# The shared expert's down products of batches 2 and 3 computed behind the first layer's slots instead of ahead of them

**Profile.** How to read it: one execution, slowest core, us unless ns; L and a number is a source line. 1 busy time by engine, 2 the same in 40 slices (tenths; PEclk the granted TensorE clock), 3 DMA queues, 4 the chain that set the end, 5 groups by cost and what they waited for, 6 DMA issues and landing times.

```text
span 613.1 us, 9682 instructions
## 1 busy us (share of the span) xinstructions
PE 510.7 (83%) x3244; PEld 403.6 (66%) x3244; DVE 453.6 (74%) x987; ACT 337.6 (55%) x622; POOL 377.8 (62%) x306
## 2 busy tenths in 40 slices
PE   8988988999997495379547956899787899999985
PEld 5665666999976254366446645443347699999965
DVE  3445484666736999999989999999759665556684
ACT  4434461444536769565956597689033354545443
POOL 1011105646776789986898799789530677777630
PEclk9989999999999698589857985999879899999997
DMA  4151301663232767354335444544000111112412
GB/s 125 51 190 57 151 0 31 218 221 84 70 67 68 252 218 229 113 189 141 122 111 185 141 148 142 175 135 132 19 19 1 40 48 49 49 47 50 126 33 80
DMA packets 42896, 66.30 MB, mean 108 GB/s; under 512 B 7473, under 2 KB 21366, under 8 KB 42336
## 3 DMA queue, kind: packets, MB, share of 16 engines
q1 hardware_dynamic: 36352, 44.31, 23.2%
q0 software_dynamic: 4768, 9.32, 6.0%
q10 hardware_dynamic: 1728, 12.06, 5.6%
HBM read 57.60 MB, written 8.52 MB: 108 GB/s over the span
## 4 chain that ended last, share of the span: by engine, by line
PE 46%; DVE 20%; issue 14%; POOL 10%; DMA 5%; ACT 4%; SPq 0%; POOLq 0%; ACTq 0%; DVEq 0%
PE ps L745 6%; PE ps L749 6%; PE ps L773 6%; PE ps L781 5%; PE ps L757 5%; DMA w<-bc_rows 5%; DVE wide L1993 4%; DVE ps L1986 4%; POOL w L2134 3%; PE ps L839 2%; DVE w L1993 2%; POOL wide L2134 2%; DVE work L1664 1%; PE ps L605 1%; POOL work L2096 1%
## 5 line engine op out<-in xcount | busy, mean ns | idle before, releaser
L2220 POOL DMA_INDIRECT rows<-xn_rows,source x78 | 80.1, 1027 | 74.8 <-DVE place L1673 24.8
L1993 DVE TENSOR_TENSOR_SCAN wide<-work,ps 128x512 f32<-128x512 f32 x86 | 99.8, 1201 | 2.1 <-POOL wide L2134 1.0
L1986 DVE TENSOR_TENSOR ps<-ps,w 128x512 f32<-128x512 f32 x128 | 81.5, 683 | 1.1 <-DMA w<-bc_rows 1.0
L1369 ACT ACTIVATE work<-work,a_neg 128x512 f32<-128x512 f32 x86 | 56.8, 712 | 14.7 <-DVE wide L1993 9.1
L1723 DVE TENSOR_TENSOR wide<-wide,ps 128x512 f32<-128x512 f32 x39 | 26.8, 688 | 42.5 <-PE ps L749 41.5
L937 PE MATMUL ps<-ident,w 128*128 128x128 f32 x192 | 33.8, 334 | 27.1 <-POOL w L2134 27.1
L2134 POOL TENSOR_TENSOR wide<-wide,w 128x1024 f32<-128x1024 f32 x22 | 52.0, 2367 | 5.5 <-DVE wide L1993 5.5
L2134 POOL TENSOR_TENSOR w<-wide,w 128x1024 f32<-128x1024 f32 (+1 forms) x21 | 49.0, 2338 | 10.2 <-DVE wide L1993 9.9
L937 PEld LDWEIGHTS ps<-ident,w 128*128 128x128 f32 x192 | 28.2, 174 | 37.3 <-POOL w L2134 32.4
L1993 DVE TENSOR_TENSOR_SCAN w<-rows,ps 128x512 f32<-128x512 f32 x42 | 48.7, 1201 | 0.0
L937 PE MATMUL ps<-ident,wide 128*128 128x128 f32 x192 | 31.3, 316 | 18.6 <-POOL wide L2134 18.5
(11 more groups left out here) (347 smaller groups left out, 1294.9 us busy)
## 6 DMA issues: line engine op xcount, KB each, us to landing
w<-bc_rows SPq DMA_DIRECT2D x128, 256.0 KB, 3.4
w<-in_w ACTq DMA_DIRECT2D x2, 2304.0 KB, 9.5
wg<-in_wg ACTq DMA_DIRECT2D x1, 2304.0 KB
wu<-in_wu ACTq DMA_DIRECT2D x1, 2304.0 KB
wd<-in_wd ACTq DMA_DIRECT2D x4, 576.0 KB
w<-y_choice SPq DMA_DIRECT2D x8, 256.0 KB, 4.2
y_slots<-yout SPq DMA_DIRECT2D x20, 64.0 KB, 2.6
rows<-xn_rows,source POOLq DMA_INDIRECT x78, 2.7
```

The source lines that it names most:

```text
L1369: last = A(dA[n % 3][:, h, lo:S], delta[n // NS % 2][:, h, lo:S], ACT.Exp, scale=a_neg[:, j + h * NS:j + h * NS + 1])
L1986: V.tensor_tensor(dbu[:, h, :], du[:, h, :], bc_all[j % 4][:, 0:S], ALU.mult).then_inc(dbu_set, 1)
L1993: V.tensor_tensor_scan(st[n % 3][:, h, :], dA[n % 3][:, h, :], dbu[:, h, :], 0.0, ALU.mult, ALU.add).then_inc(st_set if h else st_half, 1)
L2220: G.indirect_dma_start(out=xin[i % RING][:, :], out_offset=None, in_=xn_rows, in_offset=bass.IndirectOffsetOnAxis(ap=source[:, i:i + 1], a ...
```

**Old kernel.**

| | before |
|---|---|
| median of 3 runs | 613.75 us (613.09 to 614.64) |
| profiled execution: its time / span in the trace | 614.99 us / 613.1 us |
| TensorE, matmuls busy | 510.7 us (83%) |
| VectorE busy | 453.6 us (74%) |
| ScalarE busy | 337.6 us (55%) |
| GpSimd busy | 377.8 us (62%) |
| the chain that ended last, by engine | PE 46%, DVE 20%, issue 14%, POOL 10%, DMA 5%, ACT 4% |
| mean granted clock of TensorE | 0.916 |

**Computes.**

```python
x = L0_attn_x                                   # (4, 512, 128), f32
x = _layernorm(x + _L0_attn_ref(x, ...))        # attention
x = _layernorm(x + _L0_ffn_ref(x, ...))         # mixture of experts, 8 experts, top 2, and a shared one
x = _layernorm(x + _L1_attn_ref(x, ...))        # selective state space: scan over 512 steps, 16 states
x = _layernorm(x + _L1_ffn_ref(x, ...))         # gated mixture of experts

# _L0_ffn_ref
shared = jnp.einsum('td,dh->th', x_flat, shared_w1.T)
shared = jnp.einsum('th,hd->td', jax.nn.silu(shared), shared_w2.T)     # the down product of this case
gate_logits = x_flat @ gate_w.T
top_k_gates, top_k_idx = jax.lax.top_k(gate_logits, TOP_K)
top_k_gates = jax.nn.softmax(top_k_gates, axis=1)
gates = gates.at[jnp.arange(T)[:, None], top_k_idx].set(top_k_gates)
h = jnp.einsum('td,ehd->teh', x_flat, experts_w1)
expert_out = jnp.einsum('teh,edh->ted', jax.nn.silu(h), experts_w2)
selected = jnp.einsum('ted,te->td', expert_out, gates)
return (shared + selected).reshape(B, S, D)

# _L1_attn_ref, per state n of 16, e of 256
dA = jnp.exp(d_t[..., None] * A)
h = dA * h + (d_t * u_t)[..., None] * B_t[:, None, :]
y = jnp.einsum('ben,bn->be', h, C_t)
```

**Change tried.** The two down products of batches 2 and 3 leave their place ahead of the slots; TensorE issues them behind the last slot of the first layer, ahead of the states, into banks 0 and 6. Ahead of the slots TensorE now waits only for the activations of all four batches. VectorE adds the two results in the states 0 and 1 of the first sequence instead of in the slots 0 and 1. The activations `sT` must live until then, so they lie in the tile `wu`; the second layer's weights `wu`, which were loaded in one piece at slot 6, are loaded in four pieces during the states of the second sequence. The next turn and the skip product of the states wait for the sums whose banks they overwrite, and `wu` is counted by the same semaphore as before, now 144 in all.

```diff
--- before.py
+++ after.py
@@ -197,7 +197,7 @@
         lane_oh = area(2048, 2048).bitcast(BF16).rearrange("p (g r) -> p g r", g=PAIRS)
         slot_oh = area(4096, PAIRS * ROUTED // 2).bitcast(BF16).rearrange("p (g s) -> p g s", g=PAIRS)
         marks = area(4736, PAIRS * ROUTED).bitcast(BF16).rearrange("p (g c s) -> p g c s", g=PAIRS, c=2)
-        sT = [area(6720 + 2048 * k, HB, S) for k in range(2)]
+        sT = [wu[:, k * HB * S:(k + 1) * HB * S].rearrange("p (j t) -> p j t", j=HB) for k in range(2)]
 
         base = [wide[:, 0:T], area(0, T)]
         weights_at = [[w2[:, (c * QT + q) * P:(c * QT + q + 1) * P] for q in range(QT)] for c in range(2)]
@@ -242,7 +242,7 @@
         d_wide = area(11272, S)
         d_diag = [d_wide[:, 0:P], wk[:, :]]
         twice = wqk
-        own_T = [area(6152, HB, S), area(1032, HB, S), sT[1], area(6152, HB, S)]
+        own_T = [area(6152, HB, S), area(1032, HB, S), area(8768, HB, S), area(6152, HB, S)]
         early_up = [area(4104 + k * S, S) for k in range(2)]
         ps = ctx.enter_context(nc.psum_tensor("ps", [P, 8, 512], F32))
 
@@ -264,6 +264,7 @@
 
         GROUPS = ((0, 1, 2, 3), (2, 3))
         DOWN_LOADS = (2, 5, 8, 11)
+        SHARED_AT = (0, 1)
         READY = [((b + 1) * 2 * S + NE * (P - 1)) // P for b in range(NB)]
         JOIN_AT = (20, 21, 23, 24)
         FETCH_TWO_AT = ((26, 27, 28, 29), (33, 34, 35, 36))
@@ -361,9 +362,11 @@
 
 
         x_bank, y_bank = ((0, 6), (0, 3)), ((1, 7), (1, 2))
-        LOAD_AT = {0: (wg, "wg"), 6: (wu, "wu")}
+        LOAD_AT = {0: (wg, "wg")}
         def sy_bank(l, b):
 
+            if l == 0 and b >= 2:
+                return (0, 6)[b - 2]
             return 7 if l and b == 2 else 2 + b % 2
 
         pause_up = (6, 0)
@@ -482,7 +485,6 @@
             def spread_rows(b):
                 if b == 0:
                     sp.wait_ge(*down_in[0].at(ROUTED))
-                    sp.wait_ge(*sy_ps[0].at(NB))
                 sp.wait_ge(bc_stored, b * 32 + 32)
                 for j in range(NS):
                     n = b * NS + j
@@ -598,7 +600,9 @@
 
             def shared_down(l, b, parts=range(QT)):
                 pe.wait_ge(*sT_set[l].at((b + 1) * HB))
-                if b >= 2 and not (l and b == 2):
+                if l == 0 and b >= 2:
+                    pe.wait_ge(*xT_set[0].at(ROUTED))
+                elif b == 3:
                     pe.wait_ge(*base_set[l].at(b - 1))
                 for q in parts:
                     for j in range(HB):
@@ -672,7 +676,7 @@
 
             def moe(l):
                 hbank = (4, 6)
-                pe.wait_ge(*((ld_f0, 32), (ld_f1, 96))[l])
+                pe.wait_ge(*((ld_f0, 32), (ld_f1, 144))[l])
                 if l == 0:
                     pe.wait_ge(*logits_set[0].at(NB))
 
@@ -727,8 +731,7 @@
                 if l:
                     pe.wait_ge(*gate_set[1].at(HB + 2))
                 else:
-                    shared_down(0, 2)
-                    shared_down(0, 3)
+                    pe.wait_ge(*sT_set[0].at(NB * HB))
 
                 def step_fixed(i):
                     x, h, y = i + 2, i + 1, i
@@ -804,7 +807,6 @@
             def spread_taps():
                 pe.wait_ge(ld_ss, 16 * 10)
                 pe.wait_ge(diag_set, 2 + EH)
-                pe.wait_ge(*base_set[0].at(NB))
                 for k in range(2):
                     mm_(bank(2 + k), ones[:, :], tap_diag[:, k * 512:(k + 1) * 512], start=True, stop=True)\
                         .then_inc(taps_ps, 1)
@@ -819,6 +821,7 @@
                     pe.wait_ge(taps_set, 1)
                 if x == 1:
                     pe.wait_ge(delta_set, 1)
+                    pe.wait_ge(*base_set[0].at(3))
                 if x >= 2:
                     pe.wait_ge(zs_set, x * EH)
                 if x >= 3:
@@ -972,7 +975,7 @@
                 else:
                     pe.wait_ge(two, 1)
                     pe.wait_ge(zs_set, EH)
-                    pe.wait_ge(*xT_set[0].at(ROUTED))
+                    pe.wait_ge(*base_set[0].at(NB))
                     pe.wait_ge(*yout_set[0].at(ROUTED))
                 if b == NB - 1:
                     for h in range(EH):
@@ -988,7 +991,7 @@
 
                 if w is wg:
                     if g == 0:
-                        pe.wait_ge(ld_f1, 96)
+                        pe.wait_ge(ld_f1, 144)
                         pe.wait_ge(*nT_set[1].at(NB - 2))
                         pe.wait_ge(*logits_set[1].at(NB - 2))
                     else:
@@ -1042,6 +1045,8 @@
                         add_up(b * NS + (j - 2), j - 2)
 
             moe(0)
+            shared_down(0, 2)
+            shared_down(0, 3)
             for b in range(NB):
                 states(b)
             add_up(NB * NS - 2, NS - 2)
@@ -1411,11 +1416,14 @@
                         scale_rows(b + 1)
                     if before and j == 2:
                         take_xnT(b + 1)
-                    if b == 0 and j in DOWN_LOADS:
+                    if b < 2 and j in DOWN_LOADS:
                         k, n = DOWN_LOADS.index(j), (NE + 1) * HID // len(DOWN_LOADS)
-                        if k == 0:
+                        if k == 0 and b == 0:
                             act.wait_ge(*var_set[0].at(2))
-                        act.dma_start(wd[:, k * n:(k + 1) * n], a["wd"][:, k * n:(k + 1) * n]).then_inc(ld_f1, 16)
+                        if k == 0 and b == 1:
+                            act.wait_ge(*sy_ps[0].at(NB))
+                        w, name = ((wd, "wd"), (wu, "wu"))[b]
+                        act.dma_start(w[:, k * n:(k + 1) * n], a[name][:, k * n:(k + 1) * n]).then_inc(ld_f1, 16)
                     if (b, j) in ((0, 1), (1, 4)):
                         scale_fetched(b + 2)
                     if b < 2 and j == 13:
@@ -1736,8 +1744,6 @@
                         between_slots(i)
 
                 def between_slots(i):
-                    if i in (0, 1):
-                        add_base(0, 2 + i)
                     if i == 5:
                         make_taps()
                     if i in JOIN_AT:
@@ -2000,6 +2006,8 @@
                         if (b, j) in ((0, 5), (1, 9)):
                             dve.wait_ge(y_added, 2 * (b + 1))
                             added_stats(b + 2)
+                        if b == 0 and j in SHARED_AT:
+                            add_base(0, 2 + SHARED_AT.index(j))
                         if after and j == 2:
                             gate_sum(b - 1)
                         if after and j == 6:
@@ -2011,7 +2019,6 @@
 
             moe(0)
             reuse(0, NB - 1)
-            dve.wait_ge(*sy_ps[0].at(NB))
             link(V.memset(dA[0][:, 1, 0:1], 0.0))
             link(V.memset(dA[2][:, 1, 0:1], 0.0))
             V.memset(dA[1][:, 1, 0:1], 0.0).then_inc(a_set, 1)
```

**After the run.** The edit saved 0.69% of the run time.

The changed kernel takes 610.54 us (median of 20 runs, 606.70 to 613.64); the kernel before, on the same chip, 613.95 us (median of 20, 611.43 to 619.87). The ratio is 0.9931 with a 95% interval of 0.9914 to 0.9949: 4.2 us faster, between 3.1 and 5.3 us.

A forecast was written before the change was run, and what follows sets the result against it. TensorE was taken to set the pace up to the last slot, then VectorE's scans with GpSimd beside it. Sum: 613.75 - 5.2 + 1.4 - 0.1 = 609.85 us, predicted as 609.9 us, range 607.8 to 612.6.

The forecast's parts named there:

- The main cause: Ahead of the slots: 7.38 us of down products leave TensorE, which sets the pace there.
- Not all of the 7.38 us comes back, because the second gathered block lands last: Ahead of the slots: second block lands near 101.7 us, first expert product starts about 101.8 instead of 107.0 us, 5.2 us gained.
- Every slot should shift by that: In the slots and the tail behind: everything shifts by the 5.2 us gained, as slots run at TensorE's pace.
- The products fit into the gap: Behind the slots: the added 7.4 us of TensorE work fits, at full clock, in a gap of 9.41 us.
- The sums cost 1.4 us, of which GpSimd may hide part: In states 0 and 1: two sums, 0.68 us each, between VectorE's back-to-back scans lose 1.4 us; GpSimd may hide part.
- The load of wu in the second sequence's states: Second sequence's states: small row-load delay, cancelling GpSimd's hiding but for 0.1 us; at worst 6.4 us lost, 616.2 us total.

**Why the prediction was right, and where its steps missed.**

The prediction was 609.9 us, and by the measured ratio of 0.9931 (0.9914 to 0.9949) the change takes the kernel from 613.95 to 609.7 us; the median measured was 610.5 us. The main cause is the one it named: the two down products, 64 records and 7.38 us on TensorE, stood alone in front of a stage that TensorE paces, and now lie in a gap of 9.41 us where TensorE had waited for ScalarE. The first expert product comes 5.32 us sooner after the row numbers are known (5.53 instead of 10.85 us). With the new place of the activations and of the load of wu, but the products left where they were, that time stayed at 10.85 us; with the products left out behind the slots, the states began no sooner.

- **Not all of the 7.38 us comes back, because the second gathered block lands last.** Right, and nearly right in size: forecast 5.2 us, measured 5.32. The gather of the second block started at 97.76 us, its turn waited for it until 100.25 us, and the first expert product came at 100.42 us, behind that turn. The prediction did not see another wait that is close to this one: the last activation of batch 3 had run beside the down products and hidden there, and now the first turn waits for it. In three of the four traces with the products moved, that activation was done before the second block landed, and the first expert product came 5.51 to 5.53 us after the row numbers. In the fourth, with the load of wg at slot 6, it came last: 6.80 us, so only 4.05 us were gained in this stretch. The four up products ahead of the activation took 4.65 to 6.18 us in these four traces, at a granted clock that fell to 0.50, and 3.67 us at full clock in the two traces with the down products ahead of the slots. The slower stretch begins ahead of everything that was moved, and why it comes with the moved products is open.
- **"Every slot should shift by that."** This step failed, by 0.93 us: from the first expert product to the first state it took 97.05 us instead of 96.12. GpSimd starts a gather every 1.25 us and TensorE turns a block every 1.9 us, so the 7.38 us of products had also been a lead for the gathers: eight had been started when the first expert product began, against four in the changed kernel. When the load of wg, 2304 KB, was issued (103.72 us in the changed kernel), six gathers had been started there and four of their blocks turned, where before it was ten and four. Gathers then took up to 6.4 us to land instead of 2.4, and TensorE waited for rows; before, they took up to 7.8 us and TensorE waited for none. Moving that load from slot 0 to slot 6 gave back 0.92 us. The Trainium skill says in "DMA: Bandwidth & Descriptors", section "Queues, rings and completion order", that each DMA engine takes turns among the queues it has work for, a packet at a time. The trace agrees in so far as, between 103 and 112 us, 2.30 MB moved on the queue of the load and 0.30 MB on that of the gathers: these were slowed and not stopped. In which order the packets went no run here shows.
- **The products fit into the gap.** Right: 7.31 us of them at full clock, 2.26 us of idle time left, and without them the idle time was 9.0 us with the same start of the states.
- **The sums cost 1.4 us, of which GpSimd may hide part.** Forecast 1.4, measured 1.20, and GpSimd hides nothing of the delay once it is there. A sum of 0.68 us between a multiply and a scan delays the scan by 0.60 us. Six more of them cost 3.59 us, of which 3.55 us were left at the last state.
- **The load of wu in the second sequence's states** was let stand for a small loss and was the strongest way to a slower kernel (6.4 us). It cost nothing: with or without it the second sequence's 16 states took 62.7 us. The kernel issues a state's rows of B up to four states ahead, and with the load in this sequence the rows of B and C landed in 3.5 us in the median and 5.7 us at most, where four states take about 14 us. The prediction had the load share the queues with these rows; the load is issued on ScalarE's queue and the rows on SP's.

The parts measured in the traces sum to -5.32 + 0.93 + 1.20 = -3.19 us, where the prediction had -3.9: it put the loss in the slots at nothing, and this one term makes most of the difference. The ratio says -4.2 us, between -3.1 and -5.3. So the sum holds, at the edge of the interval, and that the forecast came nearer to the median than its own steps did is luck. Whether about 1 us more is gained in stages whose program is the same could not be settled: single traces differ there by more than that.

**What to carry to other kernels.**

Work in front of a stage that its engine paces is worth moving into that engine's idle time even where the other engines gain nothing, but read what had hidden behind it: here an activation, and a lead of six gathered blocks that shrank to two when a large load was issued. When a stage starts earlier, look at the bulk loads that are tied to its first steps, and move them until the lead is back (only slot 6 was tried here). A small operation put between two operations of a saturated engine costs nearly its whole duration, here 0.60 of 0.68 us, and copies of it show the price in one trace.

**What the runs showed of the hardware.**

Execution by execution, the difference between two traces can be far larger than a change. In the stretches whose program is the same in all six traces, the index was ready at 93.7 to 97.7 us, and from state 63 to the end it took 176.4 to 180.2 us, while from state 2 to state 32 the traces of before and after agree to 0.01 us. Behind the last state the two traces part and stay apart: the same instruction of VectorE comes 4.5 us later in the trace of before at its 433 us, 9.5 us at 464 us, 8.3 us at 487 us and 8.2 us at the end. So all of this stretch's difference arises in its first 50 us, and there the granted clocks of TensorE differ, as these windows show, of the kernel before and then of the kernel after (us, then busy us of PE, PEld, DVE, ACT and POOL, granted clock, DMA share, GB/s):

```profile
453.00:463.00 10.00, 10.00 (x44) 6.52 (x44) 5.51 (x25) 4.52 (x8) 2.54 (x2) 0.73 0.01 2
```

```profile
448.50:458.50 10.00, 10.00 (x81) 9.03 (x80) 8.35 (x32) 4.97 (x8) 2.59 (x2) 1.00 0.01 2
```

TensorE is busy for all of this window in both, with 44 records at a mean clock of 0.73 and 81, shorter ones among them, at full clock. In the chains of waits the two records of one 128x512 product took 1.71 us there before and 0.86 us after: the two levels of 1.2 and 2.4 GHz. What put the clock on the lower level in one trace and not in the other was not tried. The same may reach VectorE through ScalarE: in two of the six traces the third sequence's states took 2 us longer (59.8 and 59.9 us against 57.8). A window early in it, of one of the two (the load of wg at slot 6; the other, with the new load of wu alone, reads 0.71 as well), stands beside the changed kernel's:

```profile
325.00:335.00 10.00, 9.32 (x49) 6.96 (x48) 10.00 (x12) 4.99 (x9) 7.40 (x4) 0.71 0.57 183
```

```profile
325.00:335.00 10.00, 8.83 (x66) 7.47 (x65) 10.00 (x12) 5.55 (x9) 7.41 (x4) 1.00 0.59 184
```

In the two traces with a granted clock of 0.71 there, VectorE later waited 2.4 us for ScalarE's decays in that sequence; in the four at 1.00 it waited 0.6 us. That the clock is the cause was not tried.

Work that fills a gap can also keep the clock: the turn behind the slots took 1.11 us before, and 1.11 us with the moved products left out, at a granted clock of 0.50 in the 6.5 us around it; behind the moved products the same four records took 0.66 us, at 0.93. The states began no sooner for it.

So a gain of some 3 us is to be read between events inside the trace, and only many runs show it in the total.
